# Layer norm of a stage's first group moved into the stage ahead, with one shared pair of buffers for normalised rows

## The chip, the cores and the metric

The kernel runs on the 8 cores of one Trainium2 chip, each on its own share of the batch. The time is device microseconds (us) of the slowest core, from one launch. Engines: PE is TensorE, DVE is VectorE, ACT is ScalarE, POOL is GpSimd, and SP is the sync engine, which here only issues DMAs.

## The reference, cut to what matters

Eight residual stages in a row, on x of 64 sequences of 128 rows of 128 values. In every stage the rows are normalised first:

```
x = x + tanh(g_xattn[0]) * _L0_xattn_ref(_layernorm(x), ctx, ctx, ...)      # attn0: attention over 77 context rows, 16 heads
x = x + tanh(g_ffn[0])   * _L0_ffn_ref(_layernorm(x), ...)                  # ffn0: routed gated FFN
x = x + tanh(g_xattn[1]) * _L1_xattn_ref(_layernorm(x), ctx, ctx, ...)      # xattn1: cosine attention and an MLP
x = x + tanh(g_ffn[1])   * _L1_ffn_ref(_layernorm(x), ...)                  # ffn1: FFN with values rounded by a maximum over all of x
x = x + tanh(g_xattn[2]) * _L2_xattn_ref(_layernorm(x), ctx, ctx, fside, mask, ...)  # attn2
x = x + tanh(g_ffn[2])   * _L2_ffn_ref(_layernorm(x), ...)                  # ffn2: 8 experts
x = x + tanh(g_xattn[3]) * _L3_xattn_ref(_layernorm(x), ctx, ctx, mask, ...)         # attn3
x = x + tanh(g_ffn[3])   * _L3_ffn_ref(_layernorm(x), ...)                  # ffn3: 8 experts, 2 chosen
```

`_layernorm(x)` is `(x - mean) / sqrt(var + 1e-5)` along the last axis.

## The kernel before

x stays in on-chip memory (SBUF) for the whole program. A group is 4 sequences, that is 4 tiles of 128x128. The maximum in ffn1 is one over all of x, so each core computes attn0, ffn0, xattn1 and the first part of ffn1 for all 16 groups, and from there on only its own 2 groups (`OWN`). Every engine has its own hand-written program; within a stage each runs over the groups, with work for the next group or the one after placed by hand into the loop over chunks or heads of the present one. Semaphores order the engines among each other. The order in the text is the order on the engine.

Stages are separated. DVE, which writes the last of a stage's x (or sees that POOL has written it), adds to `s_stage`; `k.begin` makes every other engine, SP with its weight and context loads included, and DVE itself wait for that before its part of the next stage. The reason is memory: the scratch buffers of all stages are cut from one `arena` (`fresh`, `cut`, `two`), so a stage's buffers lie on those of the stage ahead.

A layer norm of one group takes three steps on two engines: `ln_stats` (DVE: 4 bn_stats, a short memset as a pause, 4 bn_aggr), `ln_rstd` (POOL: add epsilon, power -1/2) and `ln_apply` (DVE: 4 tensor_scalar that subtract and multiply, into `xn`). PE turns `xn` with 4 transposes (`ln_transpose`), ACT copies them out of PSUM, and projections or the router follow. In the steady state of a stage these steps run one to three groups ahead; for a stage's first group they stand right behind `k.begin`.

In attn2 and attn3 PE's first transposes also wait for `prepared`, three small DVE operations that scale biases and weights (lines 303, 309, 310), and POOL clears two buffers of values (line 968) after the first `ln_rstd`. In ffn0 and ffn2 they wait for a scaling of the down weights and four memsets (lines 1456 to 1461). ffn3 loads four pieces of w1 behind `k.begin`, which ACT and DVE split into a rounded and a remaining part ahead of the first products; ACT copies the turned rows after its share of that.

## Time and profile before

| | |
|---|---|
| median of 3 runs | 2150.71 us (2149.64 to 2150.73) |
| profiled execution, its own time | 2155.93 us |
| its span, slowest core (core 4) | 2154.1 us |
| PE, DVE, ACT, POOL busy in the span | 1917.2, 1442.2, 1054.7, 628.1 us |

The span is that from the first to the last instruction of one profiled execution on the slowest core; the busy times are sums over the whole of it, over eight stages with different limits. "Granted clock" is the share of full speed at which TensorE was clocked.

### The profile page before, as it was taken

The page shows a single profiled execution, that of the slowest core. Times are in us where ns is not written, and L with a number is a line of the kernel's source. Part 1 is how long each engine was busy: PE and PEld are TensorE (multiplying, and loading weights), DVE is VectorE, ACT ScalarE, POOL GpSimd, SP SyncE. Part 2 cuts the span into 40 slices and gives each one's busy share as a digit, 9 for nine tenths or more (in the row PEclk, how much of TensorE's full clock was granted, in tenths as well). Part 3 has the DMA queues.
Part 4 walks back from the last instruction along what each step waited for, and adds up shares of the span by engine and source line. Part 5 has one row for each costly group of instructions (what it writes and reads, how often), then busy time and mean ns, then how long its engine had stood idle before and what let it go on. Part 6 is the DMA issues. An engine that isn't in the chain of part 4 may idle for free.

```text
span 2154.1 us, 48057 instructions; the slowest of 8 cores (2133.8 to 2154.1 us)
## 1 busy us (share of the span) xinstructions
PE 1917.2 (89%) x19508; PEld 1465.3 (68%) x19508; DVE 1442.2 (67%) x3669; ACT 1054.7 (49%) x1595; POOL 628.1 (29%) x650
## 2 busy tenths in 40 slices
PE   6999999879999997999999999999953959578699
PEld 3666666668888885777777777777732336365498
DVE  3777776566666547777777777777638768548444
ACT  2555555434344424666666666666621724324221
POOL 2112211035545453233322223322203026253100
PEclk9999999979999998999999999999975975585599
DMA  6000000054453520000000000000010000210100
...
DMA packets 33026, 64.86 MB, mean 30 GB/s; under 512 B 5465, under 2 KB 11464, under 8 KB 32040
## 3 DMA queue, kind: packets, MB, share of 16 engines
...
## 4 chain that ended last, share of the span: by engine, by line
PE 53%; DVE 14%; ACT 6%; issue 4%; POOL 2%; DMA 0%; DVEq 0%; SPq 0%; POOLq 0%; ACTq 0%
PE psum L1237 6%; PE psum L1215 3%; PE psum L1217 3%; PE psum L1643 3%; PE psum L1216 3%; PE psum L1661 3%; PE psum L1595 3%; PE psum L2387 3%; PE psum L1597 3%; PE psum L1596 3%; PE psum L1609 2%; PE psum L793 2%; PE psum L1624 2%; PE psum L2106 2%; PE psum L1633 2%
## 5 line engine op out<-in xcount | busy, mean ns | idle before, releaser
L1863 POOL TENSOR_TENSOR sb_arena<-sb_arena 128x1024 f32<-128x1024 f32 x64 | 122.7, 1917 | 462.4 <-DVE sb_arena L1944 462.4
L1316 POOL TENSOR_TENSOR sb_arena<-sb_arena 128x512 f32<-128x512 f32 x144 | 186.0, 1301 | 211.1 <-DVE sb_arena L1428 133.1
L1428 DVE TENSOR_TENSOR sb_arena<-sb_arena,psum 128x512 f32<-128x512 f32 x160 | 108.4, 685 | 163.7 <-PE psum L1217 114.3
L1932 DVE TENSOR_REDUCE sb_arena<-sb_arena 77x16 f32<-77x1024 f32 (+1 forms) x128 | 154.0, 1203 | 51.0 <-ACT sb_arena L1739 31.2
L1291 ACT ACTIVATE sb_arena<-psum 128x512 f32<-128x512 f32 x160 | 95.7, 598 | 188.5 <-PE psum L1217 185.5
L1595 PE MATMUL psum<-sb_rounded 128*77 128x512 f32 (+1 forms) x384 | 181.8, 474 | 5.6 <-DVE sb_rounded L1925 3.9
L1237 PEld LDWEIGHTS psum<-sb_f_down,sb_arena 128*128 128x128 f32 x1280 | 165.8, 191 | 16.1 <-POOL sb_arena L1316 4.2
L531 ACT ACTIVATE sb_arena<-psum 77x1024 f32<-77x1024 f32 x128 | 130.9, 1024 | 93.5 <-PE psum L418 93.5
L1237 PE MATMUL psum<-sb_f_down,sb_arena 128*128 128x128 f32 x1280 | 168.9, 275 | 0.5 <-POOL sb_arena L1316 0.4
L1596 PE MATMUL psum<-sb_rounded 128*77 128x512 f32 (+1 forms) x384 | 152.3, 397 | 0.0
L1597 PE MATMUL psum<-sb_rounded 128*77 128x512 f32 (+1 forms) x384 | 152.1, 396 | 0.0
L233 POOL TENSOR_TENSOR sb_ln_ve<-sb_ln_mom,sb_eps 128x4 f32<-128x4 f32 x72 | 15.1, 210 | 431.9 <-DVE sb_ln_mom L227 431.9
L1215 PE MATMUL psum<-sb_rounded 128*128 128x512 f32 x320 | 140.6, 439 | 0.0
L1643 PEld LDWEIGHTS psum<-sb_arena 128*128 128x128 f32 x1024 | 122.5, 191 | 16.1 <-issue 10.4
L1643 PE MATMUL psum<-sb_arena 128*128 128x128 f32 x1024 | 126.1, 276 | 2.5 <-ACT sb_arena L1761 1.2
L1217 PE MATMUL psum<-sb_rounded 128*128 128x512 f32 x320 | 128.0, 400 | 0.0
L616 DVE TENSOR_REDUCE sb_arena<-psum 128x8 f32<-128x616 f32 x128 | 101.3, 792 | 38.6 <-PE psum L398 38.6
L1216 PE MATMUL psum<-sb_rounded 128*128 128x512 f32 x320 | 127.2, 397 | 0.0
L249 PE MATMUL psum<-sb_ident,sb_arena 128*128 128x128 f32 x224 | 48.7, 357 | 78.9 <-DVE sb_arena L241 75.9
L241 DVE TENSOR_SCALAR sb_arena<-sb_x,sb_ln_mom,sb_ln_rstd 128x128 f32<-128x128 f32 x288 | 103.7, 444 | 17.8 <-POOL sb_ln_rstd L235 17.8
L398 PE MATMUL psum<-sb_arena 32*128 32x308 f32 x512 | 104.7, 484 | 6.2 <-DVE sb_arena L616 6.2
L1739 ACT ACTIVATE sb_arena<-psum 128x1024 f32<-128x1024 f32 x64 | 65.4, 1022 | 82.9 <-PE psum L1597 82.9
...
## 6 DMA issues: line engine op xcount, KB each, us to landing
...
```

The lines of the kernel that those rows point to most:

```text
L531: act.activation(a.pT[m % 2][:, 2 * hf:2 * hf + 2, :], k.psum[0:S, a.ST[2 * hf]:a.ST[2 * hf] + 2, :], ACT.Exp).then_inc(s["exp"], 1)
L1215: pe.matmul(out, high, f.xh[g.u], start=True, stop=False)
L1216: pe.matmul(out, high, f.xl[g.u], start=False, stop=False)
L1217: return pe.matmul(out, low, f.xh[g.u], start=False, stop=True)
L1237: last = pe.matmul(k.bank(f.Y)[:, t * P:(t + 1) * P], f.h[c % f.ring][:, t * P:(t + 1) * P], w.down[:, c, :], start=(c == 0 and t == 0), s ...
L1316: pool.tensor_tensor(f.h[c % f.ring], f.prod[c % 2], f.spread[g.u][:, c, :], ALU.mult).then_inc(s["h"], 1)
L1595: pe.matmul(bank, high[:, own], w_high[:, cols], start=True, stop=False)
L1596: pe.matmul(bank, high[:, own], w_low[:, cols], start=False, stop=False)
L1597: last = pe.matmul(bank, low[:, own], w_high[:, cols], start=False, stop=True)
L1643: last = pe.matmul(k.bank(f.O)[:, b * P:(b + 1) * P], f.qts[:, p, :], f.ms[:, p, :], start=(p == 0), stop=(p == f.pairs - 1))
L1863: pool.tensor_tensor(q, q, f.inv[1].unsqueeze(2).broadcast_to([P, HEADS, f.hd]), ALU.mult).then_inc(s["qn"], 1)
L1932: dve.tensor_reduce(f.ss[j][0:n], f.sq[j][0:n].rearrange("p (h d) -> p h d", h=HEADS), AX, ALU.add).then_inc(s["ss" + e], 1)
```

## The change

For five of the seven stage borders (attn0 to ffn0, ffn1 to attn2, attn2 to ffn2, ffn2 to attn3, attn3 to ffn3) the three steps of the first group's layer norm leave the place behind `k.begin` and stand in the program of the stage ahead, whose first group is final by then. xattn1 and ffn1 keep theirs as they are. Since `xn` must now outlive the border, it is no longer cut from the arena: all stages but xattn1 use one pair `k.xn` allocated apart, and the arena shrinks. `early_apply` waits until every transpose of the present stage has read its buffer.

```diff
-    ARENA = 21600
+    ARENA = 20600
+        k.xn = [k.sb(f"ln_xn{u}", [P, T, P])[:] for u in range(2)]
+    def early_stats(k, dve, stage):
+        k.ln_stats(dve, k.first(stage), k.ln_first(stage))
+    def early_rstd(k, pool, stage):
+        k.ln_rstd(pool, k.first(stage), k.ln_first(stage))
+    def early_apply(k, dve, stage):
+        dve.wait_ge(k.s_xT, k.ln_first(stage))
+        k.ln_apply(dve, k.first(stage), k.ln_first(stage), k.xn)
 # TurnedAttention (attn0), DVE, in the loop over b of the last group
+                elif b == 0 and not has_next:
+                    dve.wait_ge(s["yt"], 1)
+                    k.early_stats(dve, "ffn0")
+                elif b == 2 and not has_next:
+                    k.early_apply(dve, "ffn0")
 # Attention (attn2, attn3), POOL
         k.begin(pool, w.stage)
-        k.ln_rstd(pool, k.first(w.stage), L0)
         for u in range(2):
             ins = pool.memset(a.va[u], 0.0)
...
         k.over_groups(w.stage, body)
+        k.early_rstd(pool, a.FOLLOWS[w.stage])
         add_output(k.last(w.stage))
 # Attention, DVE
         k.begin(dve, w.stage)
-        k.ln_stats(dve, first, L0)
-        k.ln_apply(dve, first, L0, a.xn)
         w.prepare(k, dve)
...
+        dve.wait_ge(s["added"], w.G0 + k.groups(w.stage) - 1)
+        k.early_stats(dve, a.FOLLOWS[w.stage])
         output(last)
+        k.early_apply(dve, a.FOLLOWS[w.stage])
         dve.wait_ge(s["added"], w.G0 + k.groups(w.stage))
         dve.sem_inc(k.s_stage, 1)
 # Swiglu (ffn2), DVE, in the loop over chunks c of the last group; POOL has early_rstd at c == 4
+                if w.layer == 2 and not has_next:
+                    if c == 3:
+                        dve.wait_ge(s["added"], f.G0 + 1)
+                        k.early_stats(dve, "attn3")
+                    elif c == 5:
+                        k.early_apply(dve, "attn3")
 # Swiglu (ffn0, ffn2), DVE, behind begin
-        k.ln_stats(dve, k.first(w.stage), L0)
-        k.ln_apply(dve, k.first(w.stage), L0, f.xn)
 # QuantFfn (ffn1), DVE
         for g in k.own():
             residual(g)
+            if g.n == 0:
+                dve.wait_ge(s["added"], 1)
+                k.early_stats(dve, "attn2")
+                k.early_apply(dve, "attn2")
 # MoeRelu (ffn3), DVE, behind begin (and its ln_rstd on POOL)
-        k.ln_stats(dve, k.first(f.stage), L0)
-        k.ln_apply(dve, k.first(f.stage), L0, f.xn)
```

The border from ffn1 to attn2 on DVE, before: L2244 and L2247 are `residual`, once for each own group; then attn2 begins with the layer norm of its first group, the three scalings, and the layer norm of its second.

```order
L2244 TENSOR_TENSOR sb_arena<-psum,sb_f_bout 128x512
L2247 TENSOR_TENSOR sb_x<-sb_x,sb_arena 128x512
L2244 TENSOR_TENSOR sb_arena<-psum,sb_f_bout 128x512
L2247 TENSOR_TENSOR sb_x<-sb_x,sb_arena 128x512
L222 BN_STATS sb_ln_stats<-sb_x 128x6 x4
L209 MEMSET sb_paused 128x1
L227 BN_AGGR sb_ln_mom<-sb_ln_stats 128x2 x4
L241 TENSOR_SCALAR sb_arena<-sb_x,sb_ln_mom,sb_ln_rstd 128x128 x4
L303 TENSOR_SCALAR sb_a_bq<-sb_a_bq 128x1
L309 TENSOR_SCALAR sb_a_wo<-sb_a_wo,sb_tanh_g 128x128
L310 TENSOR_SCALAR sb_a_bo<-sb_a_bo,sb_tanh_g 128x128
```

The same place now (line numbers of the changed kernel: 2270 and 2273 are the residual, 223 to 242 the layer norm, 315 to 322 the scalings).

```order
L2270 TENSOR_TENSOR sb_arena<-psum,sb_f_bout 128x512
L2273 TENSOR_TENSOR sb_x<-sb_x,sb_arena 128x512
L223 BN_STATS sb_ln_stats<-sb_x 128x6 x4
L210 MEMSET sb_paused 128x1
L228 BN_AGGR sb_ln_mom<-sb_ln_stats 128x2 x4
L242 TENSOR_SCALAR sb_ln_xn<-sb_x,sb_ln_mom,sb_ln_rstd 128x128 x4
L2270 TENSOR_TENSOR sb_arena<-psum,sb_f_bout 128x512
L2273 TENSOR_TENSOR sb_x<-sb_x,sb_arena 128x512
L315 TENSOR_SCALAR sb_a_bq<-sb_a_bq 128x1
L321 TENSOR_SCALAR sb_a_wo<-sb_a_wo,sb_tanh_g 128x128
L322 TENSOR_SCALAR sb_a_bo<-sb_a_bo,sb_tanh_g 128x128
```

The layer norm now stands between the two residuals, and attn2 begins with the scalings.

The border from attn2 to ffn2 on DVE, before: L1054 is `output` of the two groups, L1045 and L1048 the last softmax sums, L1456 to L1461 ffn2's preparation.

```order
L1032 TENSOR_TENSOR sb_arena<-sb_arena 128x616
L1045 TENSOR_REDUCE sb_arena<-sb_arena 128x8
L1048 RECIPROCAL sb_arena<-sb_arena 128x8
L1054 TENSOR_TENSOR sb_arena<-psum,sb_a_bo 128x512 x2
L1456 TENSOR_SCALAR sb_f_down<-sb_f_down,sb_tanh_g 128x1024
```

The same place now, up to the first operation of ffn2 (L1484 is what L1456 was).

```order
L1074 TENSOR_TENSOR sb_arena<-psum,sb_a_bo 128x512
L223 BN_STATS sb_ln_stats<-sb_x 128x6 x4
L210 MEMSET sb_paused 128x1
L228 BN_AGGR sb_ln_mom<-sb_ln_stats 128x2 x4
L1074 TENSOR_TENSOR sb_arena<-psum,sb_a_bo 128x512
L242 TENSOR_SCALAR sb_ln_xn<-sb_x,sb_ln_mom,sb_ln_rstd 128x128 x4
L1484 TENSOR_SCALAR sb_f_down<-sb_f_down,sb_tanh_g 128x1024
```

The statistics stand between the outputs of the two groups, and the four `ln_apply` operations between the last output and the signal that ends the stage, beside POOL's addition of that output to x.

## Rows read from the trace of the kernel before

**Rows 1.** Spans and mean granted TensorE clock of the cores.

```profile
core 2: 2133.8 us, clock 0.924
...
core 4: 2154.1 us, clock 0.908
```

**Rows 2.** Timeline, SP alone: first DMA issue of ffn0, attn2, ffn2, attn3, ffn3.

```profile
432.47 0.33 SPq L1160 DMA_DIRECT2D sb_arena<-in_f_gate_dram  x1
...
1751.50 0.35 SPq L721 DMA_DIRECT2D sb_arena<-in_ctx_T_dram  x1
...
1851.15 0.33 SPq L1160 DMA_DIRECT2D sb_arena<-in_f_gate_dram  x1
...
1920.76 0.33 SPq L721 DMA_DIRECT2D sb_arena<-in_ctx_T_dram  x1
...
2021.58 1.75 SPq L2328 DMA_DIRECT2D sb_arena<-in_f_w_dram  x4
```

**Rows 3.** Timeline, last group of attn0 and the start of ffn0.

```profile
408.60 0.29 DVE L639 TENSOR_TENSOR sb_x<-sb_x,psum 128x128 f32<-128x128 f32 x1 [1.55 <-PE psum L434]
...
419.57 0.29 DVE L639 TENSOR_TENSOR sb_x<-sb_x,psum 128x128 f32<-128x128 f32 x1 [2.59 <-PE psum L434]
...
433.47 0.07 DVE L1459 MEMSET sb_arena<- 128x16 f32 x1
...
436.35 1.11 DVE L241 TENSOR_SCALAR sb_arena<-sb_x,sb_ln_mom,sb_ln_rstd 128x128 f32<-128x128 f32 x4 [1.48 <-POOL sb_ln_rstd L235]
...
437.61 1.09 PE L249 MATMUL psum<-sb_ident,sb_arena 128*128 128x128 f32 x4 [5.55 <-DVE sb_arena L241]
...
444.07 0.75 DVE L1404 CAST sb_rounded<-sb_arena 128x1152 fp32r<-128x1152 f32 x1
```

**Rows 4.** Timeline, end of ffn1 and start of attn2.

```profile
1747.15 0.69 DVE L2247 TENSOR_TENSOR sb_x<-sb_x,sb_arena 128x512 f32<-128x512 f32 x1
1750.00 0.69 DVE L2244 TENSOR_TENSOR sb_arena<-psum,sb_f_bout 128x512 f32<-128x512 f32 x1 [2.16 <-PE psum L2115]
...
1754.31 3.55 POOL L968 MEMSET sb_arena<- 77x2048 f32 x2
1754.38 4.13 DVE L241 TENSOR_SCALAR sb_arena<-sb_x,sb_ln_mom,sb_ln_rstd 128x128 f32<-128x128 f32 x4 [1.54 <-POOL sb_ln_rstd L235]
...
1758.69 0.27 DVE L310 TENSOR_SCALAR sb_a_bo<-sb_a_bo,sb_tanh_g 128x128 f32<-128x128 f32 x1
...
1759.28 1.09 PE L249 MATMUL psum<-sb_ident,sb_arena 128*128 128x128 f32 x4 [9.32 <-DVE sb_arena L241]
```

**Rows 5.** Line 241 alone at attn3's start: ns least, median and most.

```profile
L241 DVE TENSOR_SCALAR sb_arena<-sb_x,sb_ln_mom,sb_ln_rstd x4: 327/1838/3537, 1923.6 to 1927.4; 128x128 f32<-128x128 f32 x4
```

**Rows 6.** Timeline of POOL and of DVE in ffn0: two overlapping operations.

```profile
485.90 1.39 POOL L1316 TENSOR_TENSOR sb_arena<-sb_arena 128x512 f32<-128x512 f32 x1 [2.61 <-DVE sb_arena L1428]
...
486.19 1.65 DVE L1416 TENSOR_TENSOR sb_rounded<-sb_arena,sb_rounded 128x512 fp32r<-128x512 f32 x1
```

**Rows 7.** Timeline, end of attn2 and start of ffn2.

```profile
1849.04 0.69 DVE L1054 TENSOR_TENSOR sb_arena<-psum,sb_a_bo 128x512 f32<-128x512 f32 x1 [6.49 <-PE psum L817]
1849.81 1.26 POOL L924 TENSOR_TENSOR sb_x<-sb_x,sb_arena 128x512 f32<-128x512 f32 x1 [5.92 <-DVE sb_arena L1054]
...
1852.12 0.13 DVE L1461 RECIPROCAL sb_f_inv_temp<-sb_f_temperature 128x1 f32<-128x1 f32 x1
...
1856.32 1.09 PE L249 MATMUL psum<-sb_ident,sb_arena 128*128 128x128 f32 x4 [7.31 <-DVE sb_arena L241]
```

**Rows 8.** Timeline, last group of ffn2 and start of attn3.

```profile
1912.14 0.69 DVE L1428 TENSOR_TENSOR sb_arena<-sb_arena,psum 128x512 f32<-128x512 f32 x1 [1.59 <-PE psum L1217]
...
1918.79 1.16 PE L1237 MATMUL psum<-sb_f_down,sb_arena 128*128 128x128 f32 x8 [0.40 <-POOL sb_arena L1316]
...
1928.48 1.09 PE L249 MATMUL psum<-sb_ident,sb_arena 128*128 128x128 f32 x4 [8.54 <-DVE sb_arena L241]
```

**Rows 9.** Timeline, start of ffn3.

```profile
2029.76 3.90 ACT L2441 ACTIVATE sb_rounded<-sb_arena 128x1024 fp32r<-128x1024 f32 x4 [12.53 <-DMA sb_arena<-in_f_w_dram]
```

More of the change, by code:

```diff
@@ L323, in __init__ @@
         k.fresh()
-        a.cT, a.xn, a.qT, a.kT = k.two(T * S), k.two(T, P), k.two(TILE), k.two(T, S)
+        a.cT, a.qT, a.kT = k.two(T * S), k.two(TILE), k.two(T, S)
         a.xnT = k.cut(TILE)
@@ L577, in body @@
                 add_bias(g.next())
+            else:
+                k.early_rstd(pool, "ffn0")
         k.ln_rstd(pool, k.first(w.stage), 0)
@@ L651, in body @@
                 elif b == 1 and k.two_ahead(g):
-                    k.ln_apply(dve, g.next().next(), g.n + 2, a.xn)
+                    k.ln_apply(dve, g.next().next(), g.n + 2, k.xn)
+                elif b == 0 and not has_next:
[3 more added lines that the diff above has]
+                    k.early_apply(dve, "ffn0")
                 if has_prev or b > 0:
@@ L666, in dve @@
         k.ln_stats(dve, first, 0)
-        k.ln_apply(dve, first, 0, a.xn)
+        k.ln_apply(dve, first, 0, k.xn)
         w.scale_queries(k, dve)
         k.ln_stats(dve, first.next(), 1)
-        k.ln_apply(dve, first.next(), 1, a.xn)
+        k.ln_apply(dve, first.next(), 1, k.xn)
         dve.wait_ge(s["ready"], 2)
@@ L693 @@
     PROJECT = 2
+    FOLLOWS = {"attn2": "ffn2", "attn3": "ffn3"}
     SC, PT, MISC, PV = (0, 2), (4, 5), 6, 7
@@ L698, in __init__ @@
         k.fresh()
-        a.cT, a.xn, a.xnT, a.qT = k.two(T * S), k.two(T, P), k.two(TILE), k.two(TILE)
+        a.cT, a.xnT, a.qT = k.two(T * S), k.two(TILE), k.two(TILE)
         a.kT, a.KM = k.two(T, S), k.two(T, HPR, S)
@@ L1071, in body @@
                 if i == 4 and k.two_ahead(g):
-                    k.ln_apply(dve, g.next().next(), L0 + g.n + 2, a.xn)
+                    k.ln_apply(dve, g.next().next(), L0 + g.n + 2, k.xn)
                 if i == 2 and has_next:
@@ L1079, in dve @@
         first, last = k.first(w.stage), k.last(w.stage)
-        k.ln_stats(dve, first, L0)
-        k.ln_apply(dve, first, L0, a.xn)
         w.prepare(k, dve)
         k.ln_stats(dve, first.next(), L0 + 1)
-        k.ln_apply(dve, first.next(), L0 + 1, a.xn)
+        k.ln_apply(dve, first.next(), L0 + 1, k.xn)
         mask_terms(first)
@@ L1128, in __init__ @@
         E = w.E
-        f.xn, f.xnT = k.two(T, P), k.two(TILE)
+        f.xnT = k.two(TILE)
         f.gate, f.up = k.cut(w.chunks, P), k.cut(w.chunks, P)
@@ L1322, in body @@
                     k.ln_rstd(pool, Group(g.n + 3, g.count, g.base), L0 + g.n + 3)
+                if c == 4 and w.layer == 2 and not has_next:
+                    k.early_rstd(pool, "attn3")
         k.begin(pool, w.stage)
-        k.ln_rstd(pool, k.first(w.stage), L0)
         k.ln_rstd(pool, k.first(w.stage).next(), L0 + 1)
@@ L1463, in dve @@
         dve.wait_ge(k.s_prep, k.prepared(w.stage))
-        k.ln_stats(dve, k.first(w.stage), L0)
-        k.ln_apply(dve, k.first(w.stage), L0, f.xn)
         first, second = k.first(w.stage), k.first(w.stage).next()
         k.ln_stats(dve, second, L0 + 1)
-        k.ln_apply(dve, second, L0 + 1, f.xn)
+        k.ln_apply(dve, second, L0 + 1, k.xn)
         if w.layer == 0:
@@ L1479, in dve @@
             k.ln_stats(dve, third, L0 + 2)
-            k.ln_apply(dve, third, L0 + 2, f.xn)
+            k.ln_apply(dve, third, L0 + 2, k.xn)
         else:
@@ L2077, in buffers @@
         f.xnT = k.cut(NB * P)
-        f.xn = k.two(T, P)
         f.hid = k.two(f.fc * TILE)
@@ L2164, in pool @@
         pool.partition_all_reduce(f.all_h, f.max_h, P, bass.bass_isa.ReduceOp.max).then_inc(s["all_h"], 1)
+        k.early_rstd(pool, "attn2")
     def dve(f, dve):
@@ L2296, in buffers @@
         k.fresh()
-        f.xn, f.xnT = k.two(T, P), k.two(TILE)
+        f.xnT = k.two(TILE)
         f.w1 = k.cut(f.CH, P)
@@ L2449, in pool @@
         k.begin(pool, f.stage)
-        k.ln_rstd(pool, k.first(f.stage), L0)
         k.over_groups(f.stage, lambda g, has_prev, has_next:
@@ L2533, in body @@
                     if m == 3:
-                        k.ln_apply(dve, g.next(), L0 + g.next().n, f.xn)
+                        k.ln_apply(dve, g.next(), L0 + g.next().n, k.xn)
                     elif m == 9:
```

16 lines of the change are left out of this document (8 added, 8 removed).

## The prediction, made before the changed kernel was run

> **What bounds the kernel now.** I first read the spans of the cores [rows 1]: one program, spans 20.3 us apart, in the order of the granted TensorE clock (0.924 on the fastest, 0.908 on the slowest). The metric is the slowest core, so I argue on core 4. Its profiled execution took 2155.9 us around a span of 2154.1 us; the runs shown have their median 5.2 us lower, at 2150.7 us, and I take the change as a difference and apply it to both. The summed busy times say little here: PE is busy for 89% of the span, but what the change touches lies at the stage borders, where PE waits.
>
> So I next located the borders by SP's first DMA issue behind each [rows 2]; it comes within about 0.1 us of the signal `s_stage`. I call that instant S, and P the instant at which PE starts the first group's transposes. PE stands idle from S to P, and what follows (ACT's copy, PE's projection or router, ACT, PE, and so on, one after the other) hangs on P. P minus S is 437.61 - 432.47 = 5.14 us in ffn0 [rows 2, 3], 1759.28 - 1751.50 = 7.78 in attn2 [rows 2, 4], 1856.32 - 1851.15 = 5.17 in ffn2 [rows 2, 7] and 1928.48 - 1920.76 = 7.72 in attn3 [rows 2, 8]. In each, the idle time is charged to DVE's line 241, the `ln_apply` that the change moves. ffn3 is different: ACT sits 12.53 us until the w1 DMA has landed [rows 9], and copies the turned rows only after the split, so there the layer norm isn't what the stage waits for.
>
> **The layer norm's own price.** In ffn0 the last preparing memset ends at 433.54, and line 241 starts at 436.35: 2.81 us, of which 1.48 is DVE waiting for POOL, so 1.33 is statistics; `ln_apply` is 1.11 more, and PE starts 0.15 after it [rows 3].
>
> **attn0 to ffn0.** Afterwards PE has only to wait for the preparation: P = 433.54 + 0.15 = 433.69 instead of 437.61, **3.92 us earlier**. The work goes into attn0's last group. Statistics (1.33) fall into a slot where DVE waits 1.55 us for PE, `ln_apply` (1.11) into one where it waits 2.59 [rows 3]; POOL has nothing to do there. Cost nothing; without that cover it would be at most 1.33 + 1.11. The next input on the chain is the pair of weight DMAs issued at S, which DVE needs for its casts, at 444.07 before and 440.15 afterwards, 7.7 us behind S [rows 2, 3]; I take them as landed, and if they were not, the gain would shrink.
>
> **ffn1 to attn2.** The norm goes between the two residuals. The first ends at 1747.84; 0.05 for a wait, 2.81 and 1.11 as above and 0.05 for another give 1751.86, but the second residual could start at 1750.00 [rows 4]. Its wait of 2.16 us covers a part, the rest delays the end of the stage and with it S, for every engine and for SP's loads: **1.86 us lost**. Behind S, DVE has only the three scalings. But POOL no longer has an `ln_rstd` there, so its two memsets of 3.55 us start with the stage. Before, line 241 ran beside those memsets and took 4.13 us for what takes 1.11 in ffn0 [rows 3, 4]; of its four instructions in attn3 one took 327 ns and the longest 3537 ns, the length of both memsets together [rows 5]. So the second and third scalings should wait out the memsets: 3.55, then 0.45 for two of them (after the memsets' end at 1757.86 three of line 241 took 0.65), then 0.32 from the end of line 310 (1758.96) to P at 1759.28 [rows 4]. P - S becomes 4.32, **3.46 us less**. Net 1.60 earlier. If no memset stood in the way, P - S would be about 1.0.
>
> **attn2 to ffn2.** Statistics fall into DVE's wait of 6.49 us ahead of the last output [rows 7]: nothing. `ln_apply` stands behind that output and ahead of the signal, at the same time as POOL's addition to x (1.26 us), which itself decides when the stage ends. No row has line 241 beside a POOL operation that reads two tensors. The nearest: DVE's line 1416 took 1.65 us when started 0.29 into one [rows 6], that is, it ended 0.55 after POOL. And line 241 waits for memsets [rows 5]. So I let them run one after the other, in either order: S is **1.11 us later** (bounds 0 and 1.11, since 1.11 beside 1.26 would hide whole). The Trainium skill's page "SBUF — State Buffer" (Who interferes with whom) speaks against the change here: a DVE operation in a two-port mode and any GpSimd operation take a shared port pair in turn, each for a whole instruction. By that rule the cost is 1.11 at this border and at the last, by the row's lower bound it is 0, and the total would be 2.2 us better. Behind S, preparation ends at 1852.25, 1.10 after S, and with 0.15 P - S is 1.25 instead of 5.17, **3.92 less** [rows 2, 7]. Net 2.81 earlier.
>
> **ffn2 to attn3.** In the last group DVE works 0.69 us and waits 1.59 us in every chunk [rows 8]; statistics (1.33) fit, `ln_apply` at chunk 5 meets POOL's multiplication and pushes chunk 6 back by up to 1.1 us. PE takes a chunk's product down two chunks later, which absorbs that; but POOL, whose period then holds 1.3 us of `ln_rstd` more, may be late for the last chunk, for which PE waits 0.40 us as it is [rows 8]. I take **0.2 us lost** (0 to 1.1). Behind S as in attn2: 7.72 - 4.32 = **3.40 less**. Net 3.20 earlier.
>
> **attn3 to ffn3.** The same `ln_apply` beside POOL's addition holds S up by **1.11 us** (0 to 1.11), and SP's w1 loads start that much later. Nothing is gained, since ACT waits for those loads far behind P [rows 9].
>
> **Elsewhere.** The shared buffers change addresses and `early_apply` waits for transposes long done: nothing. The second group's norm in each stage moves forward with the first's removal and stays off the chain.
>
> **Sum.** 3.92 + 1.60 + 2.81 + 3.20 - 1.11 = 10.4 us earlier: 2145.5 for the profiled execution, **2140.3 us** for the median. About 0.2%, or 4.3 us, is what a measurement of this kernel can tell from no change.
>
> **The rivals.**
> 1. *The scalings slip in ahead of the memsets.* For it: the first instruction of line 241 took 327 ns although a memset was already under way [rows 5]. Against: POOL has nothing before the memset, DVE has semaphores to pass and three instructions to bring through. P - S would be 1.0 instead of 4.3 in attn2 and attn3: 6.6 us more, 2133.7. Chance 0.12.
> 2. *Another input takes the norm's place at P or soon after*, as the w1 load does in ffn3: the weight DMAs, the second group's norm, or a contended port. For it: ffn3 shows it [rows 9]. Against: in the other four the idle time is charged to line 241 alone. If it took half of the 14.7 us gained at P, 7.35 less the 4.28 lost ahead of the borders leaves 3.1 us: 2147.6. Chance 0.13.
> 3. *The clock helps.* The spans differ by 20.3 us for 0.016 of clock [rows 1], with the same program. Shorter idle stretches and shifted stages could give the slowest core a third of that: 2133.5. Chance 0.14. The page "TensorE: Matmul & The Clock Gate" (What's actually happening) says that the instant of a clock change depends on where activity falls in a free-running window; by that rule a shift of 10 us reshuffles it on every core, and the spread of [rows 1] agrees.
> 4. *The clock hurts: slower.* The same reshuffle in the other direction on the slowest core. It must eat 10.4 + 4.3 = 14.7 us, which by the same ratio is 0.012 of mean clock, so it decides from a clock below 0.896; no core is below 0.908 now. Time about 2156. Chance 0.06.
>
> The forecast itself has 0.55.
>
> **How the numbers follow.** The forecast's own bounds: 2.2 us less if neither `ln_apply` meets POOL, 0.9 more if ffn2 stalls fully, and some 3 us for the clock on either side: 2135 to 2144. Rivals 1 and 3 reach down to 2133, rival 2 up to 2148. From 2131 to 2148 leaves rival 4 and the outer clock cases out, less than 2 in 10. Faster by over 0.2%: the forecast, rivals 1 and 3, and the better part of rival 2, 0.83. Within 0.2%: 0.11. Slower: 0.06.
>
> **What the profile of the changed kernel would show.** P - S of 1.2 to 1.3 us in ffn0 and ffn2 and about 4.3 in attn2 and attn3, with the scalings stretched over the memsets; the second residual of ffn1 starting behind `ln_apply`, 1.9 us later after PE's last product; in attn2 and attn3 1.1 us more between the last output and SP's first issue; ffn3 unchanged behind S. It would be wrong if P - S stayed above these while PE waits for someone else, if the scalings took under 1 us, or if stage lengths changed by more than 3 us far from the borders, with the clock.

## The result, and the profile after

| | before | changed |
|---|---|---|
| time, median | 2150.72 us | 2129.36 us (2126.73 to 2131.34) |
| profiled execution: time | 2155.93 us | 2128.84 us |
| profiled execution: span of the slowest core | 2154.1 (core 4) | 2127.0 (core 1) |

The ratio is 0.9895, with a 95% interval from 0.9877 to 0.9914: 22.6 us faster by the ratio, where 10.4 were forecast. The time lies below the range of 2131 to 2148. The changed kernel ran twice more, on two chips, with ratios of 0.9899 and 0.9896. (Executions in which one half of the chip was disturbed are left out of every ratio.)

The spans of the changed kernel, to set beside [rows 1]:

```profile
core 1: 2127.0 us, clock 0.923
...
core 3: 2115.8 us, clock 0.926
```

The same view as [rows 2], SP's first issue of ffn0, attn2, ffn2, attn3 and ffn3, on core 1, now the slowest:

```profile
432.45 0.33 SPq L1181 DMA_DIRECT2D sb_arena<-in_f_gate_dram  x1
...
1746.78 0.35 SPq L741 DMA_DIRECT2D sb_arena<-in_ctx_T_dram  x1
...
1840.73 0.33 SPq L1181 DMA_DIRECT2D sb_arena<-in_f_gate_dram  x1
...
1907.00 0.33 SPq L741 DMA_DIRECT2D sb_arena<-in_ctx_T_dram  x1
...
1994.05 1.75 SPq L2358 DMA_DIRECT2D sb_arena<-in_f_w_dram  x4
```

From issue to issue these rows give the length of each stage. The two slowest cores compare well, since both entered ffn0 at the same time (432.47 and 432.45):

| stage, us | before, core 4 | changed, core 1 | difference | forecast |
|---|---|---|---|---|
| ffn0 | 378.98 | 374.43 | -4.55 | -3.92 |
| xattn1 | 796.93 | 795.83 | -1.10 | 0 |
| ffn1 | 143.12 | 144.07 | +0.95 | +1.86 |
| attn2 | 99.65 | 93.95 | -5.70 | -3.46 + 1.11 = -2.35 |
| ffn2 | 69.61 | 66.27 | -3.34 | -3.92 + 0.2 = -3.72 |
| attn3 | 100.82 | 87.05 | -13.77 | -3.40 + 1.11 = -2.29 |
| ffn3 and the rest | 132.5 | 133.0 | +0.4 | 0 |

The differences add up to 27.1 us, more than the 22.6 by the ratio, since the profiled execution of the kernel before was 5.2 us above its median.

attn3 alone holds 11.5 us of what wasn't forecast, attn2 another 3.4. One row of the page tells at once what kind of thing that is. In the 40 slices of the span, the last eleven of the granted clock read 75975585599 before and 85886587599 after. The windows of attn2, ffn2 and attn3 say it exactly. The columns are the length, the busy time of PE, PEld, DVE, ACT and POOL with their counts, PE's granted clock and the DMA's share. Before, core 4:

```profile
1751.50:1851.15 99.65, 75.33 (x496) 50.38 (x496) 71.26 (x121) 35.12 (x57) 56.72 (x48) 0.57 0.04 10
1851.15:1920.76 69.61, 46.91 (x256) 39.90 (x256) 34.33 (x130) 19.61 (x31) 23.18 (x20) 0.76 0.21 76
1920.76:2021.58 100.82, 77.98 (x496) 52.34 (x496) 69.52 (x123) 35.29 (x57) 34.92 (x32) 0.54 0.03 7
```

The same three stages after, core 1:

```profile
1746.78:1840.73 93.95, 75.17 (x496) 50.13 (x496) 69.80 (x120) 35.00 (x57) 56.76 (x48) 0.58 0.04 11
1840.73:1907.00 66.27, 47.08 (x256) 40.02 (x256) 35.55 (x132) 19.64 (x31) 23.07 (x20) 0.77 0.21 80
1907.00:1994.05 87.05, 63.04 (x496) 42.66 (x496) 68.12 (x122) 33.88 (x57) 35.05 (x32) 0.71 0.03 8
```

In attn2 and ffn2 PE's busy time and clock hardly move: what went is idle time at the border. In attn3 the same 496 PE records take 63.04 us instead of 77.98, at a mean clock of 0.71 instead of 0.54 (1.00 is 2.4 GHz, 0.50 is 1.2 GHz). So attn3 is another kind of gain.

**The borders.** The start of attn2 in the changed kernel, where [rows 4] had line 241:

```profile
1744.25 1.12 DVE L242 TENSOR_SCALAR sb_ln_xn<-sb_x,sb_ln_mom,sb_ln_rstd 128x128 f32<-128x128 f32 x4 [1.54 <-POOL sb_ln_rstd L236]
1745.28 0.69 DVE L2270 TENSOR_TENSOR sb_arena<-psum,sb_f_bout 128x512 f32<-128x512 f32 x1
...
1746.81 3.69 POOL L987 MEMSET sb_arena<- 77x2048 f32 x2 [2.67 <-DVEq L2298]
1746.94 0.15 DVE L315 TENSOR_SCALAR sb_a_bq<-sb_a_bq 128x1 f32<-128x1 f32 x1 [0.25 <-DVEq L2298]
1747.01 1.68 DVE L321 TENSOR_SCALAR sb_a_wo<-sb_a_wo,sb_tanh_g 128x128 f32<-128x128 f32 x1
...
1747.20 1.55 DVE L322 TENSOR_SCALAR sb_a_bo<-sb_a_bo,sb_tanh_g 128x128 f32<-128x128 f32 x1
...
1749.07 1.08 PE L261 MATMUL psum<-sb_ident,sb_ln_xn 128*128 128x128 f32 x4 [5.57 <-issue]
```

The POOL row holds two memsets, 3.69 us together. Both scalings end at 1748.7, 1.9 us after the row began, so when the first memset is over and not the second. P minus S is 2.29 us, not 4.32. attn3 repeats it: 2.30. The end of attn2, the start of ffn2, and ffn2's last product:

```profile
1838.58 0.69 DVE L1074 TENSOR_TENSOR sb_arena<-psum,sb_a_bo 128x512 f32<-128x512 f32 x1 [3.82 <-PE psum L837]
1839.19 2.05 DVE L242 TENSOR_SCALAR sb_ln_xn<-sb_x,sb_ln_mom,sb_ln_rstd 128x128 f32<-128x128 f32 x4
1839.35 1.29 POOL L944 TENSOR_TENSOR sb_x<-sb_x,sb_arena 128x512 f32<-128x512 f32 x1 [3.21 <-DVE sb_arena L1074]
1840.73 0.33 SPq L1181 DMA_DIRECT2D sb_arena<-in_f_gate_dram  x1
...
1841.16 0.74 DVE L1484 TENSOR_SCALAR sb_f_down<-sb_f_down,sb_tanh_g 128x1024 f32<-128x1024 f32 x1
...
1842.44 1.09 PE L261 MATMUL psum<-sb_ident,sb_ln_xn 128*128 128x128 f32 x4 [3.90 <-DVE sb_f_inv_temp L1489]
...
1905.03 1.16 PE L1258 MATMUL psum<-sb_f_down,sb_arena 128*128 128x128 f32 x8 [0.35 <-POOL sb_arena L1337]
```

`ln_apply` does suffer from POOL's addition: 2.05 us here, 1.12 us at the border ahead, where POOL is idle. But POOL isn't held up (1.29 us, 1.26 in [rows 7]), and SP's issue comes while line 242 still runs: DVE's queue gives the signal when `added` is in, and doesn't wait for the four instructions ahead of it. The price shows behind S, where line 1484 has to wait until 1841.16 and P minus S is 1.71 us instead of 1.25. And for ffn2's last product PE waits 0.35 us, where [rows 8] had 0.40.

### The profile page after: what moved, and what is told of

It is laid out like the page before. It is cut to its first block, busy times and chain, and to the rows that moved or that the text cites. A ratio compares the mean times of both kernels' runs of the same rounds, so it can differ in the third digit from the quotient of the medians.

```text
span 2127.0 us, 48061 instructions; the slowest of 8 cores (2115.8 to 2127.0 us)
## 1 busy us (share of the span) xinstructions
PE 1893.8 (89%) x19508; PEld 1450.0 (68%) x19508; DVE 1440.7 (68%) x3669; ACT 1052.5 (49%) x1595; POOL 627.3 (29%) x650
## 4 chain that ended last, share of the span: by engine, by line
PE 51%; DVE 15%; ACT 7%; issue 4%; POOL 1%; DMA 1%; SPq 0%; DVEq 0%; POOLq 0%; ACTq 0%
PE psum L1258 6%; PE psum L1236 3%; PE psum L1238 3%; PE psum L1237 3%; PE psum L1687 3%; PE psum L1669 3%; PE psum L1621 3%; PE psum L2417 3%; PE psum L1623 2%; PE psum L1622 2%; PE psum L1635 2%; PE psum L1650 2%; PE psum L2131 2%; PE psum L1659 2%; PE psum L813 2%
## 5 line engine op out<-in xcount | busy, mean ns | idle before, releaser
L1258 PEld LDWEIGHTS psum<-sb_f_down,sb_arena 128*128 128x128 f32 x1280 | 165.8, 191 | 16.2 <-POOL sb_arena L1337 4.6
L234 POOL TENSOR_TENSOR sb_ln_ve<-sb_ln_mom,sb_eps 128x4 f32<-128x4 f32 x72 | 14.9, 207 | 417.0 <-DVE sb_ln_mom L228 417.0
L1765 ACT ACTIVATE sb_arena<-psum 128x1024 f32<-128x1024 f32 x64 | 65.4, 1021 | 83.4 <-PE psum L1623 83.4
L261 PE MATMUL psum<-sb_ident,sb_ln_xn 128*128 128x128 f32 x224 | 47.8, 352 | 59.6 <-DVE sb_ln_xn L242 31.7
L1978 DVE TENSOR_TENSOR sb_arena<-psum,sb_arena 77x1024 f32<-77x1024 f32 x64 | 78.1, 1221 | 23.8 <-PE psum L1623 19.6
```

Source lines behind the costliest of these rows:

```text
L1258: last = pe.matmul(k.bank(f.Y)[:, t * P:(t + 1) * P], f.h[c % f.ring][:, t * P:(t + 1) * P], w.down[:, c, :], start=(c == 0 and t == 0), s ...
```

## The experiments

In each, the edit is shown against the changed kernel unless said. The transposes' distance from the stage's start (P minus S) and the length of the stages are those of the profiled execution. Results first, since the experiments are read against one another:

| kernel | ratio to before (95%) | P - S attn2, attn3 | attn2 | ffn2 | attn3 |
|---|---|---|---|---|---|
| before | 1 | 7.8, 7.7 | 97.8 to 99.7 | 68.6 to 69.7 | 100.8 to 100.9 (five cores), 92.5, 96.2 (two) |
| changed | 0.9895 (0.9877 to 0.9914) | 2.3, 2.3 | 93.9 to 94.0 | 66.3 or 64.9 | 87.05 (five), 89.7 (three) |
| shared_only | 0.998 (0.995 to 1.0009) | 7.8, 7.7 | 98.0 to 99.7 | 68.3 to 69.7 | 100.8 to 100.9 (five), 92.5, 92.6, 93.8 |
| only_attn3 | 0.9965 (0.9931 to 0.9999) | 7.8, 2.3 | 97.8 to 99.7 | 68.6 to 69.7 | 90.2 to 90.3 (six), 88.6, 87.0 |
| no_attn3 | 0.994 (0.9909 to 0.9972) | 2.3, 7.7 | 94.0 | 66.3 or 64.9 | 93.8 (five), 95.3 (two), 100.9 |
| pad10 | 0.9895 (0.9809 to 0.9982) | 2.3, 7.1 | 92.0 to 94.0 | 64.9 to 66.3 | 94.9 to 95.0 (six), 94.7, 92.0 |
| pad5 | 0.9925 (0.9898 to 0.9951) | 2.3, 3.7 to 4.1 | 93.9 to 94.1 | 66.3 or 64.9 | 91.6 (two), 90.4 (two), 88.6 to 88.7 (four) |
| after_again | 0.9899 (0.9877 to 0.9922) | 2.3, 2.3 | 93.9 to 94.0 | 66.3 or 64.9 | 87.04 to 87.07 (seven), 89.7 |
| late_zeros | 0.9905 (0.9869 to 0.9941) | 1.0, 1.0 | 93.7 to 94.0 (six), 88.8 (two) | 64.9 to 65.6 | 85.7 to 90.9 |
| no_attn2 | 0.9914 (0.989 to 0.9938) | 7.8, 2.3 | 97.8 to 99.7 | 65.1 to 66.2 | 90.2 to 90.3 (six), 88.7, 87.1 |
| no_ends | 0.9923 (0.9895 to 0.995) | 2.3, 2.3 | 93.9 to 94.0 | 69.7 or 68.3 | 87.0 (six), 89.7 (two) |
| fill_before | 0.9936 (0.9914 to 0.9958) | 7.5, 7.4 | 94.3 to 96.2 | 68.3 to 69.7 | 88.8 to 93.9 |
| fill_b3 | 0.9962 (0.9949 to 0.9975) | 7.8, 7.4 or 8.1 | 97.8 to 99.7 | 68.5 to 73.4 | 88.8 (three), 92.5 (two), 93.2 to 93.9 (three) |
| fill_start | 0.9853 (0.9781 to 0.9926) | 2.0 or 3.6, 2.0 | 90.6 to 93.9 | 64.9 to 66.2 | 83.5 to 84.9 |
| fill_more | 0.9875 (0.983 to 0.9921) | 2.0, 4.4 | 88.9 to 90.8 | 65.8 to 66.3 | 87.8 to 88.0 (seven), 93.5 |
| fill_mix | 0.9881 (0.9858 to 0.9904) | 2.0, 2.0 | 90.6 to 90.8 | 66.3 or 64.9 | 83.5 (five), 87.0 (three) |

**One border at a time.** These kernels bring the first group's layer norm back to where it was, for the stages not named in a list, with all buffers shared:

```
+    EARLY = ("attn3",)            # shared_only: (), no_attn3: all but "attn3", and so on
...
+        if w.stage not in k.EARLY:
+            k.ln_rstd(pool, k.first(w.stage), L0)
...
+        if w.stage not in k.EARLY:
+            k.ln_stats(dve, first, L0)
+            k.ln_apply(dve, first, L0, k.xn)
```

The buffers alone:

> The kernel before with the two shared buffers of normalised rows alone; every layer norm is made inside its own stage, as before. Theory A (the gain is made at each border by the earlier transposes, and in attn3 also by the granted clock, which there follows from how soon PE starts again): no change, 2147 to 2155 us, attn3 92 to 101 us on the cores. Rival C (the new addresses or the shared buffers do it, for instance in attn3): attn3 at 87 to 90 us on the cores as in the changed kernel and a time near 2140.

No change that can be told, and attn3 on the values of before. Rival C falls.

> Shared buffers, and one early layer norm alone: that of attn3, made in ffn2's last group. Theory A: PE's transposes come 2.3 us behind attn3's start instead of 7.7, and attn3 takes 87 to 90 us on the cores (5.4 us from the earlier start and up to 8.4 from the clock): about 2150.7 - 13.8 = 2137 us. Rival B (attn3's clock depends on how far all the stages before it have been shifted, not on its own start): attn3 gains the 5.4 alone and takes about 95 us on the slowest cores: 2145.

P minus S went to 2.30 us, and attn3 to 87.0 to 90.3 us on all cores, all below rival B's 95, and six of them at or just above theory A's upper bound of 90. On core 6, whose attn2 and ffn2 took what they take before (99.08 and 69.65 us), attn3 took 87 instead of 100.9:

```profile
1860.17:1929.82 69.65, 47.02 (x256) 40.05 (x256) 37.41 (x143) 19.65 (x31) 24.33 (x22) 0.75 0.20 76
1929.82:2016.80 86.98, 63.01 (x496) 42.66 (x496) 65.43 (x110) 33.90 (x57) 33.82 (x30) 0.71 0.03 8
```

The total decides nothing: the ratio gives some 2143 us, with an interval of 2136 to 2150 that holds both forecasts. The profiled execution was the longest of the eight counted: two cores came into ffn0 only at 444 and 447 us, and two others took 149 and 152 us for ffn3 and the rest instead of 131 to 133.

> The changed kernel without one early layer norm: that of attn3 is made in attn3 again, the four others stay early. Theory A: transposes 7.7 us behind attn3's start, attn3 back at 100 to 101 us on the slowest cores, in all about 2129.4 + 13.8 = 2143 us. Rival B (the shift of the stages before does it): attn3 at 87 + 5.4 = 92.5 us on the slowest cores, about 2135 us.

Here both theories miss. The total tells nothing (the ratio gives some 2138 us, with an interval of 2131 to 2145 around both forecasts), but attn3 took 93.8 or 95.3 us on seven cores, more than rival B's 92.5 and far less than 100, and 100.9 on the eighth. Beside the changed kernel's cores with the same ffn2, the later start cost 4.1 us on five cores (ffn2 64.9), 8.3 on two and 13.9 on one (ffn2 66.3). With the late start the stages ahead matter, and don't settle it either: cores 1 and 7 had attn2 and ffn2 within 0.06 us of each other, and attn3 5.6 us apart. ffn2 and attn3 on core 1:

```profile
1840.68:1907.01 66.33, 47.06 (x256) 40.03 (x256) 32.46 (x119) 19.64 (x31) 21.92 (x18) 0.77 0.21 80
1907.01:2002.32 95.31, 71.33 (x496) 47.79 (x496) 72.16 (x135) 34.52 (x57) 36.10 (x34) 0.60 0.03 8
```

The same two stages on core 7:

```profile
1837.42:1903.69 66.27, 47.01 (x256) 40.00 (x256) 32.47 (x119) 19.66 (x31) 21.91 (x18) 0.77 0.21 80
1903.69:2004.60 100.91, 78.07 (x496) 52.28 (x496) 72.22 (x135) 35.34 (x57) 36.14 (x34) 0.54 0.02 7
```

Until 39.8 us behind attn3's start these two do the same, 109 PE records from the transposes on at a clock of 0.50. Then, for 13.6 us, core 1:

```profile
1946.81:1960.41 13.60, 11.39 (x123) 7.33 (x122) 13.27 (x22) 6.49 (x13) 7.20 (x7) 1.00 0.01 2
```

The same stretch of attn3 on core 7:

```profile
1943.49:1957.09 13.60, 13.60 (x72) 8.32 (x70) 9.41 (x16) 5.89 (x10) 5.25 (x5) 0.50 0.01 2
```

So what parts them is when the clock comes back. What all runs so far share: with P at 7.7 us attn3 takes 92.5 to 100.9 us, with P at 2.3 it takes 87.0 to 90.3.

> The changed kernel without one early layer norm: that of attn2 is made in attn2 again, the four others stay early. The border itself should give back 5.5 us (transposes 7.8 us behind attn2's start instead of 2.3) and win 1 to 2 us of ffn1 (142.1 to 143.2 us instead of 143.9 to 144.9), so attn2 98.0 to 99.6 us. Theory A (ffn2 and attn3 follow attn2's clock history): ffn2 and attn3 also take other values than 66.3 and 87.0, between 0 and 6 us longer: 2133 to 2139 us. Rival H (each border stands for itself): ffn2 66.3, attn3 87.0, 2133 us.

The border gave back what was expected: ffn1 142.2 to 143.1 us on every core, attn2 97.8 to 99.7. attn3 took 90.2 to 90.3 on six cores, and ffn2 65.1 to 65.4 there, values that the changed kernel has nowhere, so this border does reach two stages further; the time could not tell A from H (2132.8 us).

> The changed kernel without the early layer norms of ffn2 and ffn3, so none is made in the last group of attn2 or attn3. If the apply beside POOL's addition held the stage's signal up, SP's first issue would come 1.1 us sooner behind the last output than in the changed kernel; by the changed kernel's trace (2.15 us from the output's start to SP's issue with the apply there, 2.11 before) it comes at 2.1 us in both. ffn2 has its transposes 5.2 us behind its start again instead of 1.7, so ffn2 68.4 to 69.8 us; ffn3 unchanged at 79.5 to 81.7. Theory A: attn3 leaves 87.0 for another value because ffn2 is longer. About 2133 us with each border for itself, up to 2139 with the clock.

SP's issue comes 2.12 us behind the last output's start (2.15 with the apply there), so the signal isn't held up. attn2 stays at 93.9 to 94.0. ffn2 gives back 3.4 us, its P minus S is 5.15 again. Core 0:

```profile
1843.07 0.69 DVE L1078 TENSOR_TENSOR sb_arena<-psum,sb_a_bo 128x512 f32<-128x512 f32 x1 [6.49 <-PE psum L838]
1843.84 1.26 POOL L945 TENSOR_TENSOR sb_x<-sb_x,sb_arena 128x512 f32<-128x512 f32 x1 [5.91 <-DVE sb_arena L1078]
1845.19 0.33 SPq L1191 DMA_DIRECT2D sb_arena<-in_f_gate_dram  x1
...
1850.34 0.87 PE L262 MATMUL psum<-sb_ident,sb_ln_xn 128*128 128x128 f32 x3 [7.31 <-DVE sb_ln_xn L243]
```

attn3 kept 87.0 and 89.7 although ffn2 was 3.4 us longer: theory A missed there. The median was 2135.6 us, between the two totals.

**Does the pattern come back?**

> The changed kernel once more, beside the three below on one chip. Theory A (attn3's clock pattern follows from what PE did before on the same core, so it comes back): attn3 again at 87.0 us or 89.7 us on all cores, attn2 93.9 to 94.0, ffn2 64.9 or 66.3, about 2129 us. Rival E (the pattern is drawn anew in each execution, and the first trace was a lucky one): attn3 scattered between 87 and 96 us.

It comes back to a few hundredths of a us, on seven cores of eight, though their attn3 began at times 11 us apart. The core with ffn2 at 64.88 is the one with attn3 at 89.69, and in three executions of the changed kernel that pairing held on all 24 cores. Rival E falls. In after_five the split was four and four.

**PE alone held back.** No layer norm moves; ACT copies rows that nobody reads, and PE waits for the last copy:

```
+        if w.stage == "attn3":
+            for n in range(10):
+                act.activation(a.attT.rearrange("p (t d) -> p t d", t=T), k.first(w.stage).tiles(k.x),
+                               ACT.Copy).then_inc(k.s_tanh, 1)
+                act.wait_ge(k.s_tanh, n + 2)
...
+        if w.stage == "attn3":
+            pe.wait_ge(k.s_tanh, 11)
```

> The changed kernel, all five layer norms early, with PE alone held back in attn3: ten copies on ACT, which has nothing else to do there, must end before PE's first transposes, so these come 6.5 to 8 us behind attn3's start instead of 2.3. The copies are of no use to the result. Theory A (when PE starts again is what decides, whoever holds it): attn3 at 100 us or so on the slowest cores, about 2143 us. Rival D (it is DVE's and POOL's work, freed of the first norm, that makes attn3 shorter): attn3 longer by the pad alone, 87 + 5.4 = 92.5 us, about 2135 us.

The delay was 4.75 us (P minus S 7.06 instead of 2.3), and where ffn2 took 66.3 attn3 grew by 7.9, to 94.95. Rival D, a pad that costs only itself, falls: on the core with ffn2 at 64.9 attn3 grew by only 2.3, to 92.0. But 100 wasn't reached either, and the three counted times (2135.4 to 2137.4 us) lie beside rival D's total and not theory A's.

> The changed kernel, all five layer norms early, with five idle copies on ACT ahead of PE's first transposes in attn3, so these come some 3.8 us behind attn3's start instead of 2.3 (1.5 us later). Theory A (the start decides, in steps): attn3 longer by more or by less than the 1.5, but at one of a few values between 87 and 95 us, the same on most cores: 2130 to 2137 us. Rival D (a delay costs itself and no more): 88.5 us on the cores that had 87.0 and 91.2 on those that had 89.7, 2131 us.

A delay of 1.44 us cost 4.5 us on core 4 (attn3 91.59 against 87.05 with the same ffn2 of 66.3). On the six cores with ffn2 at 64.9 it cost -1.1 to +0.7 (88.6 to 90.4 against 89.7). So 1.5 us of start can cost three times itself, or nothing, or give something back: attn3's length is not a sum.

**The memsets out of the way.**

```
         k.begin(pool, w.stage)
+        pool.wait_ge(k.s_prep, k.prepared(w.stage))
         for u in range(2):
             ins = pool.memset(a.va[u], 0.0)
```

> The changed kernel with POOL's two memsets of the value blocks in attn2 and attn3 held back until DVE's three scalings are done. Theory F (the scalings wait for one whole memset, 1.7 us of the 2.3 between a stage's start and PE's transposes): transposes 0.9 to 1.1 us behind the start instead of 2.3 in both stages, 2.6 us less in all, 2126.8 us, unless the clock answers otherwise by a few us. Rival G (the scalings are slow by themselves or wait for something else): transposes still 2.3 us behind, no change.

Theory F holds in the mechanism: the scalings take 0.28 us each, ahead of the memsets, and PE starts 1.03 us behind the stage's start. Core 4:

```profile
1742.19 0.28 DVE L322 TENSOR_SCALAR sb_a_wo<-sb_a_wo,sb_tanh_g 128x128 f32<-128x128 f32 x1
...
1742.38 0.28 DVE L323 TENSOR_SCALAR sb_a_bo<-sb_a_bo,sb_tanh_g 128x128 f32<-128x128 f32 x1
...
1742.78 3.54 POOL L991 MEMSET sb_arena<- 77x2048 f32 x2 [3.46 <-DVE sb_a_bo L323]
...
1742.98 1.08 PE L262 MATMUL psum<-sb_ident,sb_ln_xn 128*128 128x128 f32 x4 [4.29 <-issue]
```

But the 2.6 us at the two borders didn't reach the end: attn2 stayed at 93.7 to 94.0 on six cores, attn3 was mostly 88 to 91, and the run took 2132.8 us against 2130.3 for the changed kernel on the same chip, with intervals that overlap. Where the saving went is not shown. On core 4, attn2's first 36 us ran at a lower clock than on core 4 of the changed kernel (0.50 against 0.55), but all of attn2 at a slightly higher one (0.61 against 0.59), and was as long (93.88 against 94.02). Two other cores had attn2 5.2 us shorter (88.8).

**Is it PE's idleness?** All the above moves PE's start. The last question is whether the idle time itself sets the clock, so these kernels leave the layer norms where they are and give PE products that nobody reads, into a free PSUM bank:

```
+        def fill(count):
+            for _ in range(count if w.stage in ("attn2", "attn3") else 0):
+                pe.matmul(k.bank(a.PV)[:, 0:P], k.ident[:], k.ident[:], start=True, stop=True)
...
+        fill(8)                       # fill_before and fill_b3: fill(30)
         pe.wait_ge(k.s_prep, k.prepared(w.stage))
         for step in range(4):
             project(first, step)
+            fill(3)
         scores(first, 0)
         scores(first, 1)
+        fill(24)
```

fill_more also has `fill(16)` ahead of `k.begin(pe, w.stage)`, fill_mix has that in attn2 alone, and fill_b3 fills attn3 alone.

> The kernel before (shared buffers, no layer norm early) with the same idle products in attn2 and attn3, 30 instead of 8 ahead of the transposes, which stay where they were, 7.8 us behind the start. Theory K: attn3 far below the 100.8 us that it has on most cores of the kernel before, 88 to 95, attn2 93 to 97 instead of 99: about 2135 us. Rival L: attn3 at 100.8 on most cores, attn2 at 99, 2150 us.

attn2 and attn3 got shorter (94.3 to 96.2 and 88.8 to 93.9 us) without any layer norm moved, as theory K had it. But attn2 was changed too, which is why the next one fills attn3 alone.

> The kernel before (shared buffers, no layer norm early) with idle products on PE in attn3 alone: 30 ahead of the transposes, 3 behind each projection step, 24 behind the first two score steps; they are of no use to the result. All stages up to attn3 are those of the kernel before and the transposes stay 7.4 to 7.7 us behind attn3's start. Theory K (PE's idle time at the border decides attn3's clock): attn3 at 88 to 94 us instead of 100.8, which is 7 to 12 us by the clock alone, about 2142 us. Rival M (in the run with both stages filled it was attn2's other course that changed attn3): attn3 at 100.8 on most cores, 2150 us.

This is the cleanest comparison of all. Core 5 had attn2 and ffn2 to a hundredth as core 4 before (99.65, 69.60), and the transposes come 7.43 us behind attn3's start:

```profile
1750.15:1849.80 99.65, 75.30 (x496) 50.39 (x496) 71.25 (x121) 35.13 (x57) 56.65 (x48) 0.57 0.04 10
1849.80:1919.40 69.60, 46.91 (x256) 39.93 (x256) 34.32 (x130) 19.65 (x31) 23.13 (x20) 0.75 0.21 76
1919.40:2008.18 88.78, 75.97 (x628) 56.06 (x628) 69.51 (x123) 34.25 (x57) 34.85 (x32) 0.78 0.03 8
```

attn3 takes 88.78 us instead of 100.82, with 66 idle products more (132 PE records, two for each). Cores 6 and 7 repeat it. Not every core gains: cores 2 and 3 had attn2 and ffn2 as core 2 before (98.1, 68.6) and attn3 at 92.46 us, where core 2 had 92.52, and core 4 took 93.85 where cores 6 and 7 had 96.2. Where the clock differs is seen from S to P, the next 20 us, the next 30 and the rest. Before, core 4:

```profile
1920.76:1928.48 7.72, 0.00 (x0) 0.03 (x1) 6.12 (x18) 0.00 (x0) 4.70 (x4) 0.63 0.34 83
1928.48:1948.48 20.00, 12.07 (x40) 6.46 (x40) 12.59 (x31) 5.88 (x9) 6.32 (x8) 0.50 0.00 0
1948.48:1978.48 30.00, 29.62 (x195) 19.63 (x192) 23.39 (x37) 12.79 (x22) 10.17 (x9) 0.57 0.01 1
1978.48:2021.58 43.10, 36.29 (x266) 26.22 (x264) 27.43 (x39) 16.62 (x28) 13.73 (x12) 0.53 0.00 1
```

The same four stretches of attn3 in fill_b3, core 5:

```profile
1919.40:1926.84 7.44, 6.98 (x61) 6.79 (x61) 5.84 (x17) 0.00 (x0) 4.70 (x4) 1.00 0.33 88
1926.84:1946.84 20.00, 16.91 (x124) 13.34 (x124) 15.61 (x37) 7.28 (x11) 7.20 (x9) 1.00 0.00 0
1946.84:1976.84 30.00, 25.70 (x229) 16.73 (x230) 27.67 (x43) 14.58 (x26) 13.14 (x12) 0.76 0.01 2
1976.84:2008.18 31.34, 26.38 (x216) 19.20 (x215) 20.39 (x29) 12.39 (x21) 9.81 (x8) 0.61 0.01 1
```

And in the changed kernel, core 1:

```profile
1907.00:1909.30 2.30, 0.00 (x0) 0.03 (x1) 2.10 (x5) 0.00 (x0) 2.26 (x2) 0.98 0.40 106
1909.30:1929.30 20.00, 11.47 (x40) 6.27 (x40) 12.62 (x32) 5.88 (x9) 7.70 (x9) 0.59 0.07 20
1929.30:1959.30 30.00, 25.98 (x220) 17.35 (x220) 28.32 (x45) 15.03 (x27) 12.81 (x11) 0.78 0.01 2
1959.30:1994.05 34.75, 25.59 (x248) 19.02 (x240) 25.09 (x43) 12.97 (x23) 12.27 (x11) 0.70 0.00 1
```

Before, the clock falls from 1.00 to 0.50 at 2.0 us behind S, while PE stands idle, and first comes back at 53.2. Filled, it doesn't fall over the border at all, but only 29.4 us behind S. In the changed kernel it falls as early as before, 2.2 us behind S and just ahead of PE's start (hence the mean of 0.98). What differs is that it comes back sooner, for a short time at 12.4 us and for longer at 29.5, so that the third stretch is at 0.78 and PE gets 220 records done in it instead of 195. So PE's activity over the border does set the clock there, while the earlier transposes work on it only later in the stage. The Trainium skill's page "TensorE: Matmul & The Clock Gate" (What's actually happening) has the throttled state as the default and activity as what releases it; the first two of these views agree, with 0.50 against 1.00 in the 20 us behind the transposes. (Cores 0 and 1 of fill_b3, some 4 us slower already in ffn2, at a mean clock of 0.70, aren't used.)

> The changed kernel with idle 128x128 products of the identity on PE in attn2 and attn3: 8 between the stage's start and the first transposes, 3 behind each of the four projection steps, 24 behind the first two score steps, into a PSUM bank that is free there; they are of no use to the result. Theory K (the clock falls at these borders because PE stands idle or nearly so, and PE's activity alone would hold it up): more slices at 1.00 in the first 50 us of both stages, attn3 at 80 to 85 us instead of 87, attn2 at 86 to 92 instead of 94, about 2120 us. Rival L (idle PE has no part in it): both stages as long as before or up to 2 us longer, for products in the way, 2130 to 2134 us.

attn3 came out as theory K had it, 83.5 to 84.9 us on all cores. In attn2, on five cores, the clock was at 0.50 for the 8 products, which held the transposes up to 3.6 us; four cores gained 2.2 to 3.3 us there, four nothing, outside theory K's 86 to 92. The times scatter widely (three counted, 2121 to 2131 us), so the total decides nothing.

> As the changed kernel with idle products at the start of attn2 and attn3, and 16 more between PE's last product of the stage ahead and the stage's start, so that PE is busy over most of the border. Theory K: the clock stays up longer still, attn3 and attn2 at or below their lengths with the smaller filling, 2115 to 2120 us. Rival L: no gain over the changed kernel, 2130 to 2134 us.

The 16 products ahead of attn2's start keep its clock at 1.00 over the border, and P minus S is 2.0: 90.7 us. Ahead of attn3's start they were in the way, since PE reaches them late: transposes 4.4 us behind the start, and attn3 87.8 to 88.0 us on seven cores and 93.5 on one, against 83.5 to 84.9 with the smaller filling. Theory K missed its number there; more filling isn't better when it stands before work that is ready. The time, 2127.0 us in all four executions (2126.5 to 2128.0), is inside neither forecast's range.

> The changed kernel with idle products in attn2 and attn3 as in the first filling (8, then 3 behind each step, then 24), and the 16 ahead of the stage's start in attn2 alone. Put together from the two fillings: transposes 2.0 us behind the start in both stages, attn2 90.7 us as in the larger filling, attn3 83.5 us as where ffn2 took 66.2 in the smaller one: 2129.4 - 3.3 - 3.5 = 2122.6 us. Rival N (attn3's course hangs on attn2's in a way that can't be put together): attn3 anywhere between 83 and 94 us, 2123 to 2133 us.

Put together as expected: attn2 90.6 to 90.8, attn3 83.5 us on five cores; on three it was 87.0, from an ffn2 of 66.2 to 66.3 like three of the five, which rival N allowed for. Median 2124.6 us against 2129.7 for the changed kernel beside it:

> The changed kernel once more, beside the two fillings: 2129 to 2130 us, attn2 93.9 to 94.0, attn3 87.05 or 89.7 us.

Only fill_start has a lower ratio (0.9853, from three executions and with an interval up to 0.9926). fill_mix's interval (0.9858 to 0.9904) overlaps with that of after_five (0.9881 to 0.9911): faster than before by over 0.9%, and probably, not surely, faster than the changed kernel.

## Why the prediction was wrong

The direction and the places were right, and the forecast of 10.4 us was less than half of what came. Step by step, on the slowest cores:

- **attn0 to ffn0.** P minus S 1.33 us (forecast 1.25), from 5.14. The term of 3.92 measured 3.81, the stage 4.55 shorter. Right; the weight DMAs were in no one's way.
- **ffn1 to attn2, ahead of S.** The second residual started 3.90 us behind the first one's end (1741.38 to 1745.28) instead of 2.16: 1.74 late, forecast 1.86. Right; the stage grew by 0.95 us between these two cores, and by 1.5 from no_attn2 to after_again (142.58 and 144.05, medians over the cores).
- **"The second and third scalings should wait out the memsets: 3.55".** This step failed, twice: P minus S 2.3 instead of 4.32, so the terms of 3.46 and 3.40 measured 5.49 and 5.42, and 4.05 us were missing from the sum. 3.55 is the row of two memsets, and DVE got its turn between them. Line 241's median of 1838 ns in [rows 5], about the length of one memset, had pointed to it. late_zeros shows that the rest of the wait is that one memset: 1.03 us without it.
- **"S is 1.11 us later" in attn2 and attn3.** This step failed too: S came 2.15 us after the last output's start at both borders, 2.11 before in attn2, and no_ends gives 2.12. The contention was there: line 242 took 2.05 us for 1.12, since one of its four instructions took 1285 ns and the others 333 to 336, beside a POOL addition of 1.29 us. The Trainium skill's page "SBUF — State Buffer" (Who interferes with whom) says that one of the two is blocked for the whole of the other's instruction, and the trace agrees. But DVE's signal didn't wait for those instructions. 2.22 us missing; 0.46 of it came back behind S in ffn2 (P minus S 1.71 for 1.25).
- **ffn2's last group.** 0.2 us lost forecast; PE's wait is 0.35 for 0.40: nothing lost.
- **ffn3.** Right: ACT still waits for the w1 load, and gains nothing.
- **The clock.** With the two sizes mended the sum is 10.4 + 4.05 + 2.22 - 0.46 = 16.2 us, or 2134.5, inside the range. What took the time out of it is attn3: 13.77 us shorter, of which 5.42 is P minus S and 8.35 the granted clock (0.71 for 0.54). It was named as rival 3, at 0.14, but priced as a third of the spread between cores, 6.8 us, with nothing that tied it to a stage. The mistake behind it is in the sum's form: each border was counted as its idle time and no more. (With 8.35 the sum is 24.6 us, 2126.1; the ratio gives 22.6.)

What 5.4 us of earlier start are worth in attn3 goes with one instant: how far behind attn3's start the granted clock falls from 1.00 to 0.50. The traces show it on every core, and it takes the same values with the transposes early or late:

| clock falls, us behind S | attn3, P - S 7.7 (before, shared_only, no_attn3) | attn3, P - S 2.3 (changed, its two repeats, only_attn3, no_attn2, no_ends) | difference |
|---|---|---|---|
| 0.9 to 1.0 | 92.5 to 92.6 (3 cores) | 90.2 to 90.3 (9) | 2.3 |
| 1.1 to 1.2 | 96.2 (2) | 90.3 (3) | 5.9 |
| 2.0 to 2.1 | 100.8 (5) | 88.6 to 88.7 (2) | 12.2 |
| 2.15 to 2.25 | 100.9 (6) | 87.0 to 87.1 (24) | 13.9 |
| 2.26 to 2.27 | 95.3 (2) | none | |
| 3.7 to 3.9 | 93.8 (6) | 89.7 (10) | 4.1 |

All 72 cores fit, whatever came ahead: 89.7 us follows on an ffn2 of 64.9 and of 68.3. So what the stages ahead do to attn3 goes, as far as these cores show, through this instant. Five of the eight cores before, the slowest among them, sat in the two rows where a late start is dearest, and five of the changed kernel sit where an early one is cheapest; nothing had aimed at that, so a good part of the 13.77 us is luck.

Adding up 5.42 and 8.35 is bookkeeping, too: over the stage PE's idle time didn't fall but rose, from 22.8 to 24.0 us, since a faster PE waits more for POOL (12.4 us ahead of the transposes of the probabilities instead of 6.7); its busy time fell by 14.9.

What stays open is the step from this instant to the rest of the stage. Cores 7 and 1 of no_attn3 had their clock fall 2.19 and 2.27 us behind S, did the same until 39.8, and then the clock came back at 53.4 on one and at 39.8 on the other: 5.6 us for 0.08. The table orders the cores; no run moved this instant alone. The Trainium skill's page "TensorE: Matmul & The Clock Gate" (What's actually happening) says that the moment of a change depends on where in a free-running window the first product lands; the two cores fit that, and no run here tests it.
